# Graph attention with residual and layer norm on one core: q and k evicted from PSUM by ScalarE instead of VectorE, square root moved within its stage, x's turns and roundings re-dealt over the stages

## The edit

ScalarE now brings q and k out of PSUM itself (Identity with scale and bias, to the same float32 buffer) and then rounds the high piece; VectorE's `qk_out` is gone. The one semaphore for free banks becomes three (`first_free`, `v_free`, `qk_free`), and `bank_free` waits for the one of the tile that held the bank before. In stage 3 the square root stands ahead of q's eviction instead of behind the Exps, followed by an Exp of a constant into a buffer that nothing reads. Of the six chunks of x, stage 2 turns four instead of three and stages 3 and 4 turn one and one; the lower pieces are made two, two and two in stages 3 to 5 instead of three, two, one. (Left out below: the renamed semaphore where x's first tiles, v's low piece and the start wait or signal.)

```diff
-    X_TURNS = [[], [], [0, 1, 2], [3, 4], [5], []]
-    X_CHUNKS = [[], [], [], [0, 1, 2], [3, 4], [5]]
+    X_TURNS = [[], [], [0, 1, 2, 3], [4], [5], []]
+    X_CHUNKS = [[], [], [], [0, 1], [2, 3], [4, 5]]
...
+        eps_exp = sb("eps_exp", [P, 1])
...
-        proj_free = sem("proj_free")
+        first_free = sem("first_free")
+        v_free = sem("v_free")
+        qk_free = sem("qk_free")
...
+            def bank_free(i, k, first):
+
+                if k < BANKS and first:
+                    return
+                i, k = (i, k - BANKS) if k >= BANKS else (i.before(), k - BANKS + TILES)
+                for hp in range(PAIRS):
+                    if k in (Q_AT[hp], K_AT[hp]):
+                        pe.wait_ge(qk_free, qk_of(i, hp, k == K_AT[hp]))
+                for tile, at in V_AT.items():
+                    if k == at:
+                        pe.wait_ge(v_free, v_nth(i, tile))
+
             def project(i, hp, is_k, first):
 
                 k = (K_AT if is_k else Q_AT)[hp]
                 to = ps_of(i, k)
                 if first:
                     pe.wait_ge(w_split, slot(W_K if is_k else W_Q, hp) + 1)
-                pe.wait_ge(proj_free, tiles(i, k, -BANKS))
+                bank_free(i, k, first)
...
             def qk_rounded(i, hp, is_k):
-                act.wait_ge(proj_free, tiles(i, (K_AT if is_k else Q_AT)[hp]))
+                k = (K_AT if is_k else Q_AT)[hp]
+                if hp == 0 and not is_k:
+                    act.wait_ge(const_step, i.count(CONST_STEPS, CONST_STEPS))
+                since(act, qk_ready, qk_of(i, hp, is_k) - 2)
+                act.wait_ge(proj_ready, tiles(i, k))
+                bias = (bk_by if is_k else bq_by)[:, i.parity, hp:hp + 1]
+                down = qk_down[:, i.parity, min(hp, 1), is_k:is_k + 1]
+                act.activation(qk32[:, is_k, :], ps_of(i, k)[:, :], ACT.Identity, bias=bias,
+                               scale=down).then_inc(qk_free, 1)
+                act.wait_ge(qk_free, qk_of(i, hp, is_k))
                 hi = k_hi if is_k else q_hi
                 act.activation(hi[:, hp % 2, :], qk32[:, is_k, :], ACT.Copy).then_inc(qk_hi_ready, 1)
...
                 if not last:
                     for c in X_CHUNKS[hp]:
                         x_chunk_rounded(i.next(), c)
+                if hp == 3 and not first:
+                    stds(i.before(), range(GB), 0)
+
+                    act.activation(eps_exp[:, :], eps[:, :], ACT.Exp)
                 qk_rounded(i, hp, 0)
                 if scored:
                     for half in range(2):
                         exps(*scored, half)
-                if hp == 3 and not first:
-                    stds(i.before(), range(GB), 0)
                 if turned:
                     for half in range(2):
                         pT_hi_of(*turned, half)
...
-            def qk_out(i, hp, is_k):
-                k = (K_AT if is_k else Q_AT)[hp]
-                if hp == 0 and not is_k:
-                    dve.wait_ge(const_step, i.count(CONST_STEPS, CONST_STEPS))
-                since(dve, qk_ready, qk_of(i, hp, is_k) - 2)
-                dve.wait_ge(proj_ready, tiles(i, k))
-                bias = (bk_by if is_k else bq_by)[:, i.parity, hp:hp + 1]
-                down = qk_down[:, i.parity, min(hp, 1), is_k:is_k + 1]
-                dve.tensor_scalar(qk32[:, is_k, :], ps_of(i, k)[:, :], down, bias, ALU.mult,
-                                  ALU.add).then_inc(proj_free, 1)
...
                 if not last:
                     for c in X_CHUNKS[hp]:
                         x_chunk_rest(i.next(), c)
-                qk_out(i, hp, 0)
                 if scored:
                     mask_scores(*scored, 0)
...
                 if turned:
                     turn_probs(*turned)
-                qk_out(i, hp, 1)
```

More of the change, by code:

```diff
@@ L579, in attend @@
                 if hp % (PAIRS // 2) == 0 and half == 0:
-                    pe.wait_ge(proj_free, tiles(i, V_AT[(GB - 1, 2 * hp // PAIRS)]))
+                    pe.wait_ge(v_free, v_nth(i, (GB - 1, 2 * hp // PAIRS)))
                 h = 2 * hp + half
@@ L593, in stage @@
                     if first:
-                        pe.wait_ge(proj_free, FIRST_TILES)
+                        pe.wait_ge(first_free, FIRST_TILES)
                     else:
@@ L625, in _ @@
                 if n >= BANKS:
-                    pe.wait_ge(proj_free, n - BANKS + 1)
+                    pe.wait_ge(first_free, n - BANKS + 1)
                 transpose_x(proj_ps[n % BANKS], *tile)
@@ L813, in first_x_rest @@
                                          xT[i.parity][:, 0, chunks, rows], ALU.mult,
-                                         ALU.subtract).then_inc(proj_free, 1)
+                                         ALU.subtract).then_inc(first_free, 1)
             def power_of(step, cols, diags):
@@ L949, in v_rest @@
                 dve.scalar_tensor_tensor(v_lo[:, g, heads, :], from_ps, DOWN, v_hi[:, g, heads, 0:HD], ALU.mult,
-                                         ALU.subtract).then_inc(proj_free, 1)
+                                         ALU.subtract).then_inc(v_free, 1)
             def turn_probs(i, hp):
```

## The program it belongs to

```python
q, k, v = (split_heads(x @ W + b) for W, b in ((Wq, bq), (Wk, bk), (Wv, bv)))
scores = einsum('bhqd,bhkd->bhqk', q, k) / sqrt(64) + beta * adj[:, None]
scores = where(adj[:, None] > 0, scores, -9e15)
out = einsum('bhqk,bhkd->bhqd', softmax(scores), v)       # heads joined again to 768
x = layernorm(x + out)                                    # (x - m) / sqrt(var + 1e-5), no gain
```

## Where the time went without the edit

| what | value |
| --- | --- |
| time, median of 3 runs | 2687.89 us (2685.87 to 2688.34) |
| profiled execution, own time / span | 2686.31 us / 2684.5 us |
| mean granted TensorE clock, whole span | 0.987 of full |
| granted clock from 120 to 2600 us | 1.00 |
| PE busy | 2569.8 us, 96% |
| VectorE busy | 2078.5 us, 77% |
| ScalarE busy | 1358.8 us, 51% |
| GpSimd busy | 1377.5 us, 51% |

### One profiled run, no edit

One profiled execution on the slowest core, in us unless ns is written; L12 is line 12 of the kernel. 1 busy time (PEld: TensorE's weight loads), 2 busy tenths in 40 slices (PEclk: granted clock), 3 DMA queues, 4 the chain that ended last, 5 costly groups with the idle time before them and its releaser, 6 DMA issues.

```text
span 2684.5 us, 63149 instructions
## 1 busy us (share of the span) xinstructions
PE 2569.8 (96%) x20795; PEld 1390.1 (52%) x20795; DVE 2078.5 (77%) x6463; ACT 1358.8 (51%) x3253; POOL 1377.5 (51%) x1296
## 2 busy tenths in 40 slices
PE   5999999999999999999999999999999999999995
PEld 2455555555555555555555555555555555555553
DVE  7877787877777877777777778777878777777765
ACT  2554554554555545555554555545555445555544
POOL 1455544555545555545555445555445555455554
PEclk7999999999999999999999999999999999999997
DMA  7335554445554455554455544455544555543533
GB/s 190 95 101 154 155 150 120 127 140 154 154 145 128 120 149 154 147 149 107 131 154 154 151 130 116 136 154 154 154 122 118 148 154 154 142 116 121 161 127 110
DMA packets 583174, 372.23 MB, mean 139 GB/s; under 512 B 400288, under 2 KB 524192, under 8 KB 582880
## 3 DMA queue, kind: packets, MB, share of 16 engines
q1 hardware_dynamic: 582704, 367.87, 49.2%
q0 software_dynamic: 176, 0.40, 0.1%
HBM read 217.19 MB, written 150.99 MB: 137 GB/s over the span
## 4 chain that ended last, share of the span: by engine, by line
PE 72%; DVE 11%; ACT 6%; issue 6%; POOL 4%; DMA 0%; DVEq 0%; SPq 0%; ACTq 0%; POOLq 0%
PE proj_ps L526 13%; PE proj_ps L527 13%; PE proj_ps L528 13%; PE proj_ps L546 8%; PE proj_ps L544 8%; PE proj_ps L545 8%; PE score_ps L559 5%; ACT w_raw L692 3%; DVE stats L993 2%; POOL w_raw L471 2%; PE attn_ps L585 2%; DVE w_raw L969 2%; DVE x_turned L798 2%; POOL k_lo L457 1%; PE attn_ps L587 1%
## 5 line engine op out<-in xcount | busy, mean ns | idle before, releaser
L457 POOL TENSOR_TENSOR q_lo<-qk,q_hi 128x512 f16<-128x512 f32 x192 | 222.0, 1156 | 749.8 <-ACT q_hi L655 749.8
L471 POOL TENSOR_TENSOR w_raw<-w_raw 128x512 f16<-128x512 f32 x384 | 436.3, 1157 | 273.1 <-ACT w_raw L700 273.1
L655 ACT ACTIVATE q_hi<-qk 128x512 f16<-128x512 f32 x192 | 121.0, 630 | 830.5 <-DVE qk L941 830.5
L692 ACT ACTIVATE w_raw<-w_raw,lifted 128x128 f32<-128x128 f32 x1536 | 490.8, 390 | 11.8
L969 DVE CUSTOM_DVE_ANT_0 w_raw<-score_ps,mask,s_back 128x128 f32<-128x128 f32 x1536 | 431.2, 345 | 52.7 <-DMA p_moved<-w_raw 23.7
L526 PE MATMUL proj_ps<-xT_even,w_hi 128*128 128x512 f16 x1152 | 438.5, 381 | 10.5 <-DVE w_lo L766 10.5
L527 PE MATMUL proj_ps<-xT_even,w_hi 128*128 128x512 f16 x1152 | 438.2, 380 | 0.0
L528 PE MATMUL proj_ps<-xT_even,w_lo 128*128 128x512 f16 x1152 | 438.2, 380 | 0.0
L526 PE MATMUL proj_ps<-w_raw,w_hi 128*128 128x512 f16 x1152 | 436.6, 379 | 0.0
L528 PE MATMUL proj_ps<-w_raw,w_lo 128*128 128x512 f16 x1152 | 436.6, 379 | 0.0
L527 PE MATMUL proj_ps<-w_raw,w_hi 128*128 128x512 f16 x1152 | 436.5, 379 | 0.0
(11 more groups left out here) (120 smaller groups left out, 5182.7 us busy)
## 6 DMA issues: line engine op xcount, KB each, us to landing
p_moved<-w_raw SPq DMA_DIRECT2D x768, 128.0 KB, 2.3
w_raw<-p_moved SPq DMA_DIRECT2D x192, 512.0 KB, 3.3
x_in<-in_x_dram SPq DMA_DIRECT2D x128, 384.0 KB, 6.1
y_even<-in_x_dram SPq DMA_DIRECT2D x16, 1536.0 KB, 9.3
w_raw<-in_x_dram SPq DMA_DIRECT2D x16, 1536.0 KB, 8.7
out_dram<-y_even SPq DMA_DIRECT2D x16, 1536.0 KB, 7.4
out_dram<-w_raw SPq DMA_DIRECT2D x15, 1536.0 KB, 7.9
adj_in<-in_adj_dram SPq DMA_DIRECT2D x32, 256.0 KB, 3.6
```

The lines of the kernel that those rows point to most:

```text
L457: pool.tensor_tensor(lo[:, hp % 2, :], qk32[:, is_k, :], hi[:, hp % 2, :], ALU.subtract).then_inc(qk_ready, 1)
L471: pool.tensor_tensor(lo, p_turned[:, :, half, :, :], hi, ALU.subtract).then_inc(pT_split, 1)
L692: done = act.activation(probs[:, :, half, g, :], probs[:, :, half, g, :], ACT.Exp, bias=lifted[:, at:at + 1], scale=-1.0)
```

## Expected

TensorE was taken to bound the kernel, waiting about 1.35 us per group for k's low piece; 32 x 1.0 to 1.35 us gives 32 to 43 us, so 2646 us was predicted, 2638 to 2668 in 8 of 10 cases.

## Measured

Change in run time: -1.8%.

The changed kernel takes 2639.01 us (median of 4 runs, 2638.3 to 2639.37) against 2687.32 us: a ratio of 0.982, 95% interval 0.9803 to 0.9837, 48.3 us less. The range on record was 2638 to 2668 us; the time lies at its lower end.

A forecast was written before the change was run, and what follows sets the result against it.

The forecast's parts named there:

- TensorE's one wait in the middle: Mid-run, TensorE waits only for k's low piece, 44.7 us in 33 waits, about 1.35 us per group; most or all goes.
- the chain would get 0.4 to 1.7 us shorter: Stage 3: Exps start 0.2 us sooner to 1.1 us later, with 1.50 us of table load and square root gone behind them.
- about 0.6 more by the earlier moments: Stage 3: one turn less ahead of the statistics brings the moments earlier, adding about 0.6 us to the path's shortening.
- whether Sqrt's table load would wait for the moments: ScalarE, stage 3: q's rounding ends at 1076.1, or at 1077.4 if the first table load waits for the moments too.
- The work forecast between the moments and the end of q's rounding: ScalarE from 1072.93: square root 0.30, Exp's table 1.28, small Exp 0.30, q's eviction 0.65, rounding 0.63, so 1076.1.
- k's eviction on ScalarE: Adds some 0.65 us on ScalarE in each stage; little expected to show, as k's low piece stands behind the probabilities' on GpSimd.
- the Exps were compared with the end of q's rounding before: Stage 3, ScalarE: rounding ended at 1076.26 before, so the Exps start between about 0.2 us sooner and 1.1 us later.
- q's eviction, 0.72 us off VectorE ahead of the mask: Stage 3, VectorE: q's eviction, 0.72 us until the next instruction, leaves the stretch ahead of the mask, shortening the scores' path.
- The strongest way to a slower kernel: ScalarE brings k out late behind Exps and probabilities; scores wait in several stages, 1.0 us more per group, 2720 us; slower 0.04.

## Afterwards

### Why the prediction was right, and where it was not

The main cause of the 48.3 us: stage 3, where the layer norm of the group before and the chunks of the next x stand in the way of the scores' chain, ended too late for TensorE by 1.31 and 1.68 us in turn, 1.50 us in the mean of 30 groups. TensorE waited 44.7 us for k's low piece between 200 and 2600 us before and not at all between 120 and 2540 us after, where it is busy for all 2420 us. Two small parts of the change are enough for this, the new dealing of x and the earlier square root: those two without the eviction took 2635.4 us, the whole change 2639.0 us. The new dealing with the eviction, without the square root's move, was enough as well, at 2639.2 us; the dealing alone took 2651.2 us.

Point by point:

- That TensorE's one wait in the middle bounds the kernel, and that it would go: right. 45.8 of the 47.5 us between the spans are that wait. Its size was taken too low. The forecast divided 44.7 us by 32 groups, but the stretch from 200 to 2600 us holds only some 29.5 groups of 81.3 us, so the wait was some 1.5 us per group and not 1.35. At most 32 x 1.35 = 43 us were forecast, and 48.3 us were gained, so the time came out at the lower end of the range.
- That the chain would get 0.4 to 1.7 us shorter, and about 0.6 more by the earlier moments, 2.3 us at most: right in kind and too low in size, 2.47 us in the group read. The prediction left open whether Sqrt's table load would wait for the moments. It did not: the load ran from 1052.69 to 1053.97 us, while ScalarE had nothing else, and the square root then waited 1.12 us for the moments. The work forecast between the moments and the end of q's rounding, 3.2 us, measured 3.19 us.
- Two steps of that sum missed, one in each direction, and it is luck that they nearly cancel. The moments came 0.17 us earlier (0.35 us in the mean of 30 groups) and not 0.6 us: k's eviction on ScalarE, of which little was expected to show, puts off v's rounding, which starts 0.65 us behind q's first matmul instead of 0.20 us. And the Exps were compared with the end of q's rounding before, 1076.26 us, while they then waited 0.45 us more for the masks, a wait that is gone after the change. Two lines of ScalarE's timeline before:

```profile
1068.24 0.49 ACT L662 ACTIVATE v_hi<-proj_ps 128x384 f16<-128x384 f32 x1 [0.27 <-PE proj_ps L546]
...
1076.71 0.30 ACT L687 ACTIVATE lifted<-negmax,lift 128x4 f32<-128x4 f32 x1 [0.45 <-DVE negmax L969]
```

- That q's eviction, 0.72 us off VectorE ahead of the mask, is part of the gain: this step failed as an account of the parts. The eviction alone made the kernel 1.4% slower, 2724.7 us, and the change without it lost nothing. In the whole change the Exps wait for q's rounding on ScalarE and no longer for the masks. The sum took the eviction as time removed from one engine, and not as a change of when GpSimd starts. In the kernel before, q's eviction stood behind the chunks of x in VectorE's own order, so GpSimd's low piece of q could never run beside them. Evicted by ScalarE, q is ready early, GpSimd starts in the middle of three chunks, and they take 2.92 us instead of 2.02 us. With that GpSimd instruction put behind its additions to y in each stage, the chunks took 2.02 us again and the time fell from 2724.7 to 2673.5 us.
- The strongest way to a slower kernel was named as k coming late on ScalarE. That way exists but is small: with the eviction alone and GpSimd's subtraction moved out of the chunks' way, the mask starts 0.30 us sooner in the group read (7.17 against 7.47 us behind q's first matmul), not 0.72 us, since v's rounding in stage 3 comes 0.44 us later behind k's on ScalarE. The large price was the collision of the subtraction with the chunks, which the prediction did not have.
- Why the collision does not show in the whole change: in stage 3 two chunks are left instead of three, and the square root holds q's eviction back until 1056.81 us, when the chunks (1054.98 to 1056.34 us) are done. With the eviction and the new dealing, without the square root's move, the subtraction still meets the last chunk; there it is the subtraction that takes longer (1.41 us), the chunks keep their mean of 737 ns, and the time is 2639.2 us.

The parts do not add up. Alone they measured 34.7 us less (square root), 37.3 us less (dealing), 36 us more (eviction). Dealing with square root reaches 2635.4 us and dealing with eviction 2639.2 us, which is all there is to take while TensorE stays the limit: once k's low piece is ready before TensorE asks, a shorter chain only makes slack, here some 1.1 us in the group read. The lengths of the chain do add up where the two parts that only change an order are concerned: in the mean of 30 groups k's low piece ends 1.0 us sooner with the square root alone, 1.3 us with the dealing alone and 2.3 us with both. Whether square root and eviction would do without the new dealing is not shown.

### What to carry to other kernels

Measure how late a chain is at the engine that waits, and stop counting savings beyond that: here 1.5 us per group was the whole prize, and two cheap changes of order were enough. When work moves to another engine, ask what it lets start earlier and beside what that will now run; an order that looks like a delay can be what keeps two engines apart. Run the parts alone: a bundle that is 1.8% faster held one that was 1.4% slower by itself.

### What the runs showed of the hardware

VectorE and GpSimd held each other up when VectorE's chunk (two inputs in SBUF) and GpSimd's subtraction (two inputs in SBUF) ran at the same time, and the one that started later paid. With ScalarE evicting q and nothing else changed, the chunk that started behind the subtraction took 1.64 us instead of 0.74 us. With the new dealing as well, the subtraction started beside the last chunk and took 1.38 to 1.61 us instead of 1.16 us, while no chunk was longer. The masks, with one input in PSUM, showed no such change: in the kernel before they run beside the subtraction, each in 0.35 us as elsewhere:

```profile
1076.33 1.16 POOL L457 TENSOR_TENSOR q_lo<-qk,q_hi 128x512 f16<-128x512 f32 x1 [5.93 <-ACT q_hi L655]
...
1076.59 0.35 DVE L969 CUSTOM_DVE_ANT_0 w_raw<-score_ps,mask,s_back 128x128 f32<-128x128 f32 x1
```

The Trainium skill, page "SBUF — State Buffer", section "Who interferes with whom", states that a VectorE instruction with two SBUF inputs contends with a GpSimd instruction that reads SBUF, that the shared port pair is an exclusive lock, and that issue order decides who blocks. The traces agree: 0.90 us more for the chunk that came second, up to 0.45 us more for the subtraction where it came second.

A switch of ScalarE's table cost 1.29 us here, from the load's start at 1055.41 us to the start of the Exp behind it at 1056.70 us. The Trainium skill, page "ScalarE: Activation LUTs", section "What ACT_TABLE_LOAD costs", gives about 1283 ns for the load, which this trace shows, and some 1380 ns for a drain with it, which did not appear in this stretch; the measured 1.29 us is what counts here.
